# Adding transfers of expert rows in whole rows, or in left and right halves with a chain each

**Profiler page.** How to read it: one execution, slowest core, us unless ns; L and a number is a source line. 1 busy time by engine, 2 the same in 40 slices (tenths; PEclk the granted TensorE clock), 3 DMA queues, 4 the chain that set the end, 5 groups by cost and what they waited for, 6 DMA issues and landing times. The chain is left out here.

```text
span 1998.5 us, 26535 instructions
## 1 busy us (share of the span) xinstructions
PE 1668.1 (83%) x9045; PEld 1004.3 (50%) x9045; DVE 1154.3 (58%) x2950; ACT 665.7 (33%) x1408; POOL 460.6 (23%) x384
## 2 busy tenths in 40 slices
PE   4288999878999987899998789999870888888893
PEld 0176554657655465765546566554650433433341
DVE  2556887755688775567877457787768212222221
ACT  2213555122355512235551132556210222222221
POOL 2000112610011261001126200112531233333332
PEclk9598999899899988989998899999995989998997
DMA  8776322327632232773223276322314989888873
GB/s 349 284 197 177 65 85 75 122 101 211 186 66 86 70 126 87 217 188 71 85 71 121 91 207 180 81 96 70 116 53 119 285 229 256 229 251 231 228 190 40
DMA packets 105402, 299.53 MB, mean 150 GB/s; under 512 B 23590, under 2 KB 24242, under 8 KB 99222
## 3 DMA queue, kind: packets, MB, share of 16 engines
q1 hardware_dynamic: 94012, 271.17, 44.6%
q0 software_dynamic: 11264, 26.75, 6.6%
HBM read 221.85 MB, written 75.47 MB: 149 GB/s over the span
## 5 line engine op out<-in xcount | busy, mean ns | idle before, releaser
L862 ACT ACTIVATE p_buf<-pA 128x512 f32<-128x512 f32 (+3 forms) x512 | 240.1, 497 | 240.0 <-PE pA L1474 174.9
L723 POOL TENSOR_TENSOR h_hi<-od,tmp 128x512 fp32r<-128x512 f32 x32 | 41.1, 1285 | 903.4 <-DVE tmp L1176 882.3
L1372 DVE SCALAR_TENSOR_TENSOR ye<-pC,gath,gbs 96x512 f32<-96x512 f32 x64 | 47.8, 747 | 281.9 <-DMA out<-ye,idu 261.5
L1639 PE MATMUL pA<-weg,gt 128*96 128x384 f32 x512 | 200.8, 541 | 1.1 <-ACT gt L898 0.6
L1470 PE MATMUL pA<-q_stk,k_stk 97*128 97x512 f32 (+3 forms) x512 | 192.0, 399 | 11.6 <-DMA q_stk<-mrow 10.5
L1454 PE MATMUL pD<-k_stk,q_stk 97*128 97x512 f32 (+3 forms) x512 | 191.8, 392 | 4.7 <-DVE mx L1147 4.7
L1147 DVE CUSTOM_DVE_ANT_0 pD<-pD,mask 128x512 f32<-128x512 f32 (+3 forms) x344 | 167.4, 508 | 16.4 <-PE pD L1454 14.3
L1500 PE MATMUL pC<-p_buf,ones 128*32 128x512 f32 (+3 forms) x1536 | 160.4, 505 | 0.0
L791 POOL DMA_INDIRECT out<-ye,idu x64 | 91.8, 1434 | 275.7 <-issue 210.3
L1487 PE MATMUL pC<-p_buf,v_rows 128*32 128x512 f32 (+3 forms) x1536 | 149.5, 492 | 0.9 <-ACT od L469 0.9
L1144 DVE TENSOR_REDUCE mx<-pD 128x1 f32<-128x512 f32 x168 | 112.2, 686 | 57.0 <-PE pD L1454 56.6
(11 more groups left out here) (225 smaller groups left out, 3194.3 us busy)
## 6 DMA issues: line engine op xcount, KB each, us to landing
weg<-in_w_gu SPq DMA_DIRECT2D x64, 768.0 KB, 7.4
q_stk<-scr_qk SPq DMA_DIRECT2D x48, 512.0 KB
k_stk<-scr_qk SPq DMA_DIRECT2D x48, 512.0 KB
wed<-in_w_dn SPq DMA_DIRECT2D x64, 384.0 KB, 5.6
scr_qk<-hi_s SPq DMA_DIRECT2D x64, 256.0 KB, 2.1
scr_qk<-lo_s SPq DMA_DIRECT2D x64, 256.0 KB, 2.3
x_rows<-in_x SPq DMA_DIRECT2D x10, 1024.0 KB, 9.3
wq<-scr_w SPq DMA_DIRECT2D x10, 1024.0 KB, 7.2
```

The costliest lines, as they stand in the source:

```text
L862: act.activation(p_buf[n % NPB][:, j, q0:CH], score_bank[v % 3][:, q0:CH], ACT.Exp).then_inc(s["ex"], 1)
L1372: dve.scalar_tensor_tensor(out=ye[r % NY][:, :], in0=pC[0:CAP, r % 2, :], scalar=gath[r % NW][:, bass.ds(e + D, 1)], in1=gbs[r % 2][:, :], ...
L1639: last = pe.matmul(pA[0:CAP, r % 2, 0:2 * F], gt[r % 2][:, k, :], weg[r % NW][:, k, :], start=k == 0, stop=k == KT - 1)
```

**Timings so far.**

| what | value |
|---|---|
| time, median of 3 runs | 1993.47 us (1985.62 to 2000.87) |
| time of the profiled execution | 2000.21 us |
| its span | 1998.5 us |
| TensorE busy | 1668.1 us, 83% of the span |
| VectorE busy | 1154.3 us, 58% |
| GpSimd busy | 460.6 us, 23% |
| mean granted TensorE clock | 0.917 |
| DMA, mean over the span | 150 GB/s |
| first and last adding transfer issued | 1567.4 and 1987.2 us |

**Computes.**

```python
E, K, H, F = (64, 6, 512, 192)
T = 2 * 256
CAP = 2 * (T * K // E)                      # 96 rows of each expert
buf = jnp.zeros((E, CAP + 1, H), x.dtype).at[se, slot].set(x[tok])[:, :CAP]
h = silu(einsum('ech,ehf->ecf', buf, w_gate)) * einsum('ech,ehf->ecf', buf, w_up)
out = einsum('ecf,efh->ech', h, w_down)
gathered = out[se, minimum(pos, CAP - 1)] * valid[:, None]
y = segment_sum(gathered * w, tok, num_segments=Tn)
...
x = x + gb * (y + shared)                   # x: (4, 1024, 512)
```

**Modification.** Each expert's adding transfer becomes two, of 256 columns each. The output is seen as half rows, and two tables of indices (`2 * row` and `2 * row + 1`) address them. Each half has a semaphore of its own: a half of an expert waits for the same half of the expert before. VectorE waits for both halves before it writes a buffer again.

```diff
+DHF = D // 2
...
         idu = at("idu", 125 * KiB + 512, [CAP, E], U32)
+        idh = [at(f"idh{h}", (125 * KiB + 768, 144 * KiB)[h], [CAP, E], U32) for h in range(2)]
...
+            out_halves = out.rearrange("t (h d) -> (t h) d", h=2)
+
             def scatter(e):
                 pool.wait_ge(s["ye"], e + 1)
-                if e:
-                    pool.wait_ge(s["sc"], e * 16)
-                pool.sem_inc(s["pas"], 1)
-                pool.indirect_dma_start(out, bass.IndirectOffsetOnAxis(ap=idu[:, e:e + 1], axis=0), ye[e % NY][:, :], None,
-                                        compute_op=ALU.add).then_inc(s["sc"], 16)
+                for h in range(2):
+                    if e:
+                        pool.wait_ge(s[f"sc{h}"], e * 16)
+                    pool.sem_inc(s["pas"], 1)
+                    pool.indirect_dma_start(out_halves, bass.IndirectOffsetOnAxis(ap=idh[h][:, e:e + 1], axis=0),
+                                            ye[e % NY][:, h * DHF:(h + 1) * DHF], None,
+                                            compute_op=ALU.add).then_inc(s[f"sc{h}"], 16)
...
             for e in range(NW):
                 gather(e)
+            pool.wait_ge(s["idt"], 4)
             for e in range(E):
                 scatter(e)
                 if e + NW < E:
                     gather(e + NW)
-            pool.wait_ge(s["sc"], 16 * E)
+            for h in range(2):
+                pool.wait_ge(s[f"sc{h}"], 16 * E)
...
             dve.tensor_copy(idu[:, :], pA[0:CAP, 0, 0:E]).then_inc(s["idt"], 1)
+            for h in range(2):
+                dve.tensor_scalar(idh[h][:, :], pA[0:CAP, 0, 0:E], 2.0, float(h), ALU.mult, ALU.add).then_inc(s["idt"], 1)
...
                 if r >= NY:
-                    dve.wait_ge(s["sc"], (e - (NY - 1)) * 16)
+                    for h in range(2):
+                        dve.wait_ge(s[f"sc{h}"], (e - (NY - 1)) * 16)
...
-            pe.wait_ge(s["idt"], 2)
+            pe.wait_ge(s["idt"], 4)
```

More of the change, by code:

```diff
@@ L243 @@
     "ye": "weighted rows",
-    "sc": "rows added to the output",
+    "sc0": "left half of the rows added to the output",
+    "sc1": "right half of them",
 }
```

**Effect.** Change in run time: -0.72%.

The kernel after the change takes 1981.73 us (median of 20 runs, 1968.98 to 1992.02), the kernel before, measured beside it, 1993.87 us (1981.43 to 2005.67). The ratio is 0.9928, with a 95% interval of 0.9911 to 0.9945: about 14 us or 0.7% faster. The forecast was 1980 us, with a range of 1945 to 2012.

What follows compares the result with a forecast made beforehand. The prediction took the expert phase to be bound by one chain of adding transfers, 6.66 us a step. About 6.4 us per expert, 0.25 us less over some 55 experts, gives 14 us: predicted 1980 us, range 1945 to 2012.

Steps and rivals of the forecast that it cites:

- The bound: Expert phase: an adding transfer is issued only after the one before has landed, 6.66 us a step; TensorE needs about 5.1.
- the 90 forecast as the most: Expert phase: at most about 1.5 us of 6.66 can be won per expert, near 90 us in all.
- The size: Expert phase: about 6.4 us per expert, 0.25 us less over some 55 experts, 14 us; predicted 1980 us.
- Landing stretches with load: Adding transfers: landing stretches with load, so part of what the second chain hides returns as waiting behind weights; no separate size.
- The DMA floor of 6.0 to 6.3 us: DMA engines in the expert phase: with doubled rows, their work per expert is the floor, 6.0 to 6.3 us.
- GpSimd's issues still fit: GpSimd in the expert phase: issuing both halves and 0.93 us more, with gaps, takes about 4.7 us per expert, which fits.
- The price of the doubled rows: DMA engines: two half rows cost a fifth to a third more than a whole one, 0.3 to 0.6 us per expert.
- The end of the phase gains little: Last experts, with the weights in: little gain, since GpSimd's issues nearly fill it; no separate size.
- The way to the slow side: DMA engines: half rows cost almost whole ones, over 1 us more per expert, about 2013 us; slower by over 1% 0.25.

**Why the prediction was right, and which of its steps were wrong.**

**The bound, right.** The forecast took the expert phase to be bound by one chain: an adding transfer goes out only after the one before has landed, 6.66 us a step where TensorE needs about 5.1. With the chain loosened to every second expert, whole rows as before and odd experts in another tensor, the kernel took 1911.8 instead of 1992.3 us (ratio 0.959), and TensorE was busy without a break. In the trace of the kernel before, each of the 63 later transfers goes out after the landing of the one before, 60 of them by 0.8 us: 5.81 us of landing and 0.85 until the next issue, both on the mean, are the whole step of 6.66. TensorE's lower granted clock in this phase (0.93 from 1700 to 1750 us) therefore doesn't set the step. So 81 us did lie in this chain, near the 90 forecast as the most.

**The size, right by 2 us: about 6.4 us a step and 1980 us.** Measured: 6.42 us in the middle of the phase, and 1981.7 us (ratio 0.9928). That the number came out so close is partly luck: the forecast took 6.4 us from a limit of the DMA engines that the runs don't bear out and expected little from the end of the phase, which gave 6.0 of the 23.8 us between the two traces.

**Why so little of 81 us: the main cause.** Halving the rows doesn't let an expert overtake its predecessor: each half still waits for the landing of the same half of the expert just before. And GpSimd issues both halves and the gather in one order, so a half that waits holds the other. With four chains, each half waiting for that of two experts before, the kernel took 1912.8 us with the same halves, rows and issues, and TensorE set the step. With the left halves alone, one chain of halves took 1948.3 us: shorter transfers win about 46 us by ratio (median landing 4.6 us, step 5.83), and the second half gives 31 of them back.

In the change's trace the left halves land as soon as alone, in 4.6 us by the median, and the right ones in 5.2. What grew is the time from a left half's landing to the next left half's issue, 1.38 us on the mean where it is 0.85 alone: over 63 steps 33 us, of which the steps whose right half had waited make about 30. In a run whose right halves waited only for the expert two before, 16 of the 31 us came back (ratio 0.9846). There the right halves no longer held the left ones, but these landed later, in 5.4 us by the median. So what stays lost there, 15 us, lies in the landing with the right halves' transfers beside it, and not in GpSimd's issue time. This last reading rests on one trace, of the longest of the four executions.

**"Landing stretches with load", right.** With most of the down weights' traffic left out, the kernel before took 1930.1 us instead of 1992.3 (one run) and its median landing fell from 5.3 to 4.5 us. The Trainium skill, "DMA: Bandwidth & Descriptors", section "Latency and other measured facts", puts the latency of memory at 0.2 us on average and 2 us at high load, and says that lighter load makes a DMA's fixed cost smaller. The trace agrees in kind: 4.1 us is the least landing of a whole row, 5.3 the median beside the weights and 9.0 at a DMA share of 1.05.

**The DMA floor of 6.0 to 6.3 us, wrong.** The forecast read the engines' packet time per expert as the next limit. There is no such floor: with whole rows and two chains a step took 5.24 us, with the packets' share at 1.05. A row of the kernel before showed it ahead of any run: from 1580 to 1600 us TensorE was busy without a break at a share of 1.04. The 6.4 us came from the halves' landing and from the waits of the two chains in GpSimd's one order.

**"GpSimd's issues still fit", right as a sum, wrong as a reason to leave them out.** They come to the 4.7 us that were forecast, less than a step. But the forecast put the waits between them at nothing, and these waits give back at least 16 of the 46 us that shorter transfers win.

**The price of the doubled rows, wrong in size.** 0.3 to 0.6 us of DMA work more per expert was estimated; the queues show 0.15 (5.68 to 5.83 us). With every chain loosened, where TensorE sets the step, halves took 1912.8 us and whole rows 1911.8: no cost that can be measured.

**"The end of the phase gains little", wrong.** It was held that GpSimd's issues nearly fill a step there. But the gathers are over by then, and two issues with their gaps take 3.4 us. The last experts follow each other in 4.14 us where they took 4.94, 0.8 us less each. The halves land sooner there, in 3.3 instead of 4.1 us at the least. The Trainium skill, "DMA: Bandwidth & Descriptors", section "Anatomy of one DMA — SWDGE (gpsimd) path", splits a DMA into a fixed part of about 2 us and a part that grows with the bytes. The trace agrees in kind: if halving the bytes saves 0.8 us, an estimated 2.5 of the 4.1 us don't depend on them, GpSimd's issue of 1.4 us among them.

**The way to the slow side, not taken.** It was that a half row costs an engine almost what a whole one does, over 1 us more per expert; the queues show 0.15. Splitting can lose, but elsewhere: with both halves on one chain the kernel took 2038.2 us, since the second issue then lies on the chain.

**What to carry to other kernels.**

When a chain of dependent transfers sets the pace, ask how many steps of work may be in flight, not how large a transfer is: pieces of the same step with a chain each still wait one landing per step, and won 0.7% here, while letting every second expert go its own way won 4.1%, with the final sum of the two tensors not counted. A landing time read from a kernel that a chain holds back is not the one that a faster kernel will have: it went from 5.3 to 9.0 us when TensorE ran at its own pace. Before splitting an issue, add up all issues and gaps of the engine that makes them: at 4.7 us in a step of 5.24, a wait of over half a microsecond between them shows in the time.

**What the runs showed of the hardware that was not expected.**

The share of the DMA engines' time can be read at 1.03 to 1.07 over 50 us while TensorE is busy without a break, so 0.86 was no sign of an engine almost full. An issue of 96 half rows takes GpSimd 1.41 us, about the same as of 96 whole rows, 1.44 us: half the bytes save nothing there.
